# Scan stage of a four-layer tower: TensorE's loop written out, decays issued four slots earlier, rounding moved to ScalarE

### What does this kernel compute?

```python
dt = softplus(dt_low @ dt_w.T + dt_b)
A = -exp(A_log)
def step(h, inps):
    dt_t, B_t, C_t, u_t = inps
    dA = exp(dt_t[:, :, None] * A)
    h = dA * h + dt_t[:, :, None] * B_t[:, None, :] * u_t[:, :, None]
    y = einsum('bdn,bn->bd', h, C_t)
    return h, y
_, ys = scan(step, h0, (dt, Bm, Cm, xc))
y = (ys + D_param * xc) * silu(z)
out = y @ out_w.T
```

### Which lines change?

TensorE's program for the stage is generated tile by tile with no loop; the other engines keep theirs. ScalarE issues the decay of slot j + 4 at slot j, before its other work of the slot. The rounding of 1 + exp(-|x|) is done by two ScalarE operations instead of one on VectorE, and the subtraction that follows moves from GpSimd to VectorE. Semaphores are renamed to match.

```diff
@@ -2146,6 +2146,7 @@
     DEEP = 8
     QUADS = SLOTS // QUAD
     LAG = 6
+    AHEAD = 4
     per_slot = [n for q in range(QUADS) for n in ((1, 1, 1, 2) if q in (2, 3, 4, 5) else (0, 1, 1, 1))]
     due = [list(range(sum(per_slot[:j]), sum(per_slot[:j + 1]))) for j in range(SLOTS)]
     with ExitStack() as ctx:
...
@@ -2325,10 +2326,12 @@
                     nc.vector.scalar_tensor_tensor(out=clip[:, k, :], in0=(ring1 if k else ring0)[:, :], scalar=0.0, in1=mag[:, k, :],
                                                    op0=ALU.max, op1=ALU.add).then_inc(clip_ready, 1)
 
-                def round_off(k, n):
-
-                    wait_reuse(dve, dt_ready, n * 2 + k - 1)
-                    nc.vector.tensor_scalar(rounded[:, k, :], mag[:, k, :], 1.0, 1.0, ALU.add, ALU.subtract).then_inc(rounded_ready, 1)
+                def remainder(k, n):
+
+                    kk = n * 2 + k
+                    dve.wait_ge(rounded_ready, kk + 1)
+                    dve.wait_ge(clip_ready, kk + 1)
+                    nc.vector.tensor_tensor(clip[:, k, :], clip[:, k, :], rounded[:, k, :], ALU.subtract).then_inc(rest_ready, 1)
 
                 def gate(k, n):
                     kk = n * 2 + k
@@ -2360,7 +2363,7 @@
                             silu_u(j // 4, f, 1 - p)
                         if j in (8, 12):
                             clipped(j // 12, f)
-                            round_off(j // 12, f)
+                            remainder(j // 12, f)
                     if exists(n - 1):
                         if j == 12:
                             gate(1, n - 1)
@@ -2378,18 +2381,12 @@
 
             @block.gpsimd
             def _(pool):
-                def remainder(k, n):
-                    kk = n * 2 + k
-                    pool.wait_ge(clip_ready, kk + 1)
-                    pool.wait_ge(rounded_ready, kk + 1)
-                    nc.gpsimd.tensor_tensor(rounded[:, k, :], clip[:, k, :], rounded[:, k, :], ALU.subtract).then_inc(dt_chain, 1)
-
                 def time_step(k, n, p):
                     kk = n * 2 + k
-                    pool.wait_ge(dt_chain, kk + 1)
+                    pool.wait_ge(rest_ready, kk + 1)
                     pool.wait_ge(ln_ready, kk + 1)
                     wait_reuse(pool, decay_ready, (kk - (1 if k == 0 else 3)) * NST)
-                    nc.gpsimd.tensor_tensor(dt[:, k * (1 + p), :], mag[:, k, :], rounded[:, k, :], ALU.add).then_inc(dt_ready, 1)
+                    nc.gpsimd.tensor_tensor(dt[:, k * (1 + p), :], mag[:, k, :], clip[:, k, :], ALU.add).then_inc(dt_ready, 1)
 
                 def scaled_input(k, n, p):
                     kk = n * 2 + k
@@ -2409,8 +2406,6 @@
                 def slot(j, n, p):
                     f = n + 1
                     if exists(f):
-                        if j in (9, 13):
-                            remainder(j // 13, f)
                         if j in (15, 17):
                             time_step(j // 17, f, 1 - p)
                         if j in (16, 19):
@@ -2461,11 +2456,15 @@
                     nc.scalar.activation(mag[:, k, :], (ring1 if k else ring0)[:, :], ACT.Abs).then_inc(mag_ready, 1)
                     act.wait_ge(mag_ready, kk + 1)
                     nc.scalar.activation(mag[:, k, :], mag[:, k, :], ACT.Exp, scale=-1.0).then_inc(exp_ready, 1)
+                    act.wait_ge(exp_ready, kk + 1)
+                    wait_reuse(act, rest_ready, kk - 1)
+                    nc.scalar.activation(rounded[:, k, :], mag[:, k, :], ACT.Copy, bias=1.0).then_inc(plus_ready, 1)
+                    act.wait_ge(plus_ready, kk + 1)
+                    nc.scalar.activation(rounded[:, k, :], rounded[:, k, :], ACT.Copy, bias=-1.0).then_inc(rounded_ready, 1)
 
                 def logarithms(n):
                     for k in range(2):
                         act.wait_ge(clip_ready, n * 2 + k + 1)
-                        act.wait_ge(rounded_ready, n * 2 + k + 1)
                         nc.scalar.activation(mag[:, k, :], mag[:, k, :], ACT.Ln, bias=1.0).then_inc(ln_ready, 1)
 
                 def copy_duT(k, n):
@@ -2493,8 +2492,9 @@
                     if j == 0 and isinstance(n, int) and n == -1:
                         spread(0, 0)
                         tanh_u(0, 0)
-                    if exists(n):
-                        decay(j, n, p)
+                    tile, side = (n, p) if j + AHEAD < SLOTS else (f, 1 - p)
+                    if exists(tile):
+                        decay((j + AHEAD) % SLOTS, tile, side)
                     if exists(n - 1) and j == 20:
                         copy_gated(1, n - 1)
                     if exists(n):
@@ -2687,7 +2687,9 @@
                                 skip_input(back // NST, tile, p if a >= LAG else 1 - p)
                             add_state(back, tile)
 
-                sweep(pe, slot, SLOTS)
+                for n in range(-1, TILES + 1):
+                    for j in range(SLOTS):
+                        slot(j, n, n % 2)
 
 
 NP = NE // 2
```

More of the change, by code:

```diff
@@ L2184, in mamba @@
         names = ("turned xp_ready conv_ready th_ready u_ready z_ready zth_ready zg_ready low_ps low_ready dt_ps mag_ready exp_ready ln_ready "
-                 "clip_ready rounded_ready dt_chain dt_ready du_ready bt_ps bt_ready blocks_written duT_ps duT_ready filled decay_ready "
+                 "clip_ready plus_ready rounded_ready rest_ready dt_ready du_ready bt_ps bt_ready blocks_written duT_ps duT_ready filled decay_ready "
                  "scanned weighted skipped summed gated_done gT_ps gT_ready out_ready h_done c_written setup setup_a zeros_set rows_in").split()
         (turned, xp_ready, conv_ready, th_ready, u_ready, z_ready, zth_ready, zg_ready, low_ps, low_ready, dt_ps, mag_ready, exp_ready, ln_ready,
-         clip_ready, rounded_ready, dt_chain, dt_ready, du_ready, bt_ps, bt_ready, blocks_written, duT_ps, duT_ready, filled, decay_ready,
+         clip_ready, plus_ready, rounded_ready, rest_ready, dt_ready, du_ready, bt_ps, bt_ready, blocks_written, duT_ps, duT_ready, filled, decay_ready,
          scanned, weighted, skipped, summed, gated_done, gT_ps, gT_ready, out_ready, h_done, c_written, setup, setup_a, zeros_set, rows_in) = map(sem, names)
```

### What does the profiler show before the change?

One profiled execution on the slowest core, in us unless ns is written; L12 is line 12 of the kernel. 1 busy time (PEld: TensorE's weight loads), 2 busy tenths in 40 slices (PEclk: granted clock), 3 DMA queues, 4 the chain that ended last, 5 costly groups with the idle time before them and its releaser, 6 DMA issues. The chain is left out here.

```text
span 4871.4 us, 94527 instructions
## 1 busy us (share of the span) xinstructions
PE 3803.1 (78%) x34074; PEld 2313.6 (47%) x34106; DVE 3052.3 (63%) x4044; ACT 2380.3 (49%) x3586; POOL 2384.8 (49%) x2053
## 2 busy tenths in 40 slices
PE   5898888788888788788368777777777777786797
PEld 3566222244444222355246555555555555565232
DVE  3434666577777677565657666667666667676332
ACT  2332545466666344335345555555555555553354
POOL 7511000155555111235658777777777777786100
PEclk9998999899999899889778888888888888887899
DMA  3000000000000000000145555555555555553001
GB/s 78 16 1 10 23 0 0 5 2 2 2 2 2 1 0 0 0 0 1 41 148 186 170 169 173 166 168 173 168 167 178 170 177 169 177 178 122 0 0 35
DMA packets 174751, 374.79 MB, mean 77 GB/s; under 512 B 95708, under 2 KB 104296, under 8 KB 141288
## 3 DMA queue, kind: packets, MB, share of 16 engines
q1 hardware_dynamic: 170344, 365.94, 24.5%
q0 software_dynamic: 4096, 4.20, 0.5%
HBM read 355.32 MB, written 14.75 MB: 76 GB/s over the span
## 5 line engine op out<-in xcount | busy, mean ns | idle before, releaser
L2353 DVE TENSOR_TENSOR_SCAN G_state<-G_decays,G_drive_ps 128x512 f32<-128x512 f32 x1024 | 1178.5, 1203 | 570.2 <-PE G_drive_ps L2630 342.6
L2407 POOL TENSOR_TENSOR G_state<-G_state,G_c_wide 128x512 f32<-128x512 f32 x1024 | 1282.2, 1276 | 484.5 <-DVE G_state L2353 427.8
L2630 PE MATMUL G_drive_ps<-G_diag,G_duT 32*128 32x128 f32 x8192 | 364.1, 319 | 440.5 <-DVE G_state L2353 329.6
L2646 PE MATMUL G_y_ps<-ident,G_state 128*128 128x128 f32 x4096 | 618.1, 299 | 0.9 <-POOL G_state L2407 0.9
L2646 PEld LDWEIGHTS G_y_ps<-ident,G_state 128*128 128x128 f32 x4096 | 515.9, 155 | 145.2 <-issue 102.3
L2630 PEld LDWEIGHTS G_drive_ps<-G_diag,G_duT 32*128 32x128 f32 x8192 | 303.9, 215 | 501.0 <-DVE G_state L2353 349.4
L2488 ACT ACTIVATE G_decays<-G_dt,G_af 128x508 f32<-128x508 f32 x512 | 337.7, 709 | 1.6 <-DVE G_state L2353 1.2
L2488 ACT ACTIVATE G_decays<-G_dt,G_ab 128x508 f32<-128x508 f32 x512 | 332.1, 710 | 0.7
L1226 POOL TENSOR_TENSOR C_e<-C_e 128x512 f32<-128x512 f32 x128 | 162.4, 1269 | 263.0 <-ACT C_e L1286 263.0
L869 DVE TENSOR_TENSOR L0m_hid<-L0m_hid,L0m_cw_ps 128x1024 f32<-128x1024 f32 x128 | 156.2, 1220 | 138.1 <-PE L0m_cw_ps L1008 109.2
L1365 PE MATMUL C_eT_ps<-ident,C_e 128*128 128x128 f32 x1024 | 167.3, 286 | 74.4 <-ACT C_eT L1292 74.4
(11 more groups left out here) (440 smaller groups left out, 7778.2 us busy)
## 6 DMA issues: line engine op xcount, KB each, us to landing
G_c_wide<-G_c_rows SPq DMA_DIRECT2D x256, 1024.0 KB, 5.2
G_diag<-G_blocks SPq DMA_DIRECT2D x256, 256.0 KB, 5.8
h<-in_positions_dram SPq DMA_DIRECT2D x1, 4096.0 KB, 12.9
G_xn_rows<-G_xn_chunk SPq DMA_DIRECT2D x8, 512.0 KB, 2.6
G_xn<-G_xn_rows SPq DMA_DIRECT2D x32, 128.0 KB, 3.9
G_c_rows<-G_low SPq DMA_DIRECT2D x256, 8.0 KB, 3.8
out_dram<-h SPq DMA_DIRECT2D x1, 4096.0 KB
G_blocks<-G_state SPq DMA_DIRECT2D x2, 1056.0 KB
```

The costliest lines, as they stand in the source:

```text
L2353: nc.vector.tensor_tensor_scan(state[:, slot % RING, :], decays[:, slot % DEEP, :, :].rearrange("p g t -> p (g t)"), fed, 0.0, ALU.mult, A ...
L2407: nc.gpsimd.tensor_tensor(here, here, c_wide[:, slot // QUAD % 2, slot % QUAD, :], ALU.mult).then_inc(weighted, 1)
L2630: ins = nc.tensor.matmul(drive_ps[:, g, b * P:(b + 1) * P].rearrange("p (j s) -> p j s", s=QUAD), duT[rows, k, b, :], diag[rows, k, b, :, ...
L2646: ins = nc.tensor.matmul(y_ps[:, k, g * P:(g + 1) * P], state[:, slot % RING, g * P:(g + 1) * P], ident[:, :], start=False, stop=(s == NST ...
```

### What were the times without the change?

| what | value |
|---|---|
| time, median of 3 (range) | 4871.29 us (4862.24 to 4876.28) |
| the profiled execution's own time; its span | 4873.19 us; 4871.4 us |
| first and last scan start | 2484.0 and 4466.2 us |
| busy in the span: TensorE, VectorE, ScalarE, GpSimd | 78%, 63%, 49%, 49% |
| scans (VectorE) | 1024 x 1203 ns; idle before them 342.6 us for TensorE, 227.6 us for ScalarE |
| weighing by C (GpSimd) | 1024 x 1276 ns |
| granted TensorE clock, mean of the span | 0.890 |

### What did the forecast say?

The prediction took a chain of VectorE's four scans and TensorE's refill as the bound. Gains of 107, 180 and 27 us sum to 314 (4,557 us); about 45 come back; it predicted 4,600 us, between 4,530 and 4,700.

### Faster or slower?

Faster: a run takes 6.2% less time than it did.

The changed kernel takes 4,567.69 us (4,566.15 to 4,568.37, 4 runs) against 4,870.64: a ratio of 0.9379, interval 0.9363 to 0.9395, 303 us less. The prediction was 4,600 us with a range of 4,530 to 4,700.

The account below looks back on a forecast made before the run.

Parts of the forecast that it names:

- What bounds the stage: Scan stage: VectorE's four scans per quad, then TensorE's refill of the one drive buffer; undisturbed 52.1 us per tile against 61.9.
- The back edge: TensorE's loop: VectorE stands 9.16 us there against 0.91 inside; writing the loop out gains 13 x 8.25 = 107 us.
- a straight program does not stall: TensorE's written-out program: no instruction stalls expected, as it has no issue wait between 2380 and 2625 us.
- the strongest way to a slower kernel: TensorE's straight program stalls twice per tile, 64 stalls instead of 13: 421 us against 207, about 5,085 us; slower 0.03.
- The decays: VectorE waits 227.6 us for ScalarE's decays; issuing them four slots earlier was taken to gain 180 us.
- The rounding: VectorE swaps a 1,088 ns operation for a subtract priced at 672 ns: 64 x 0.416 = 27 us gained.
- ScalarE's new operations have room: ScalarE's four new copies per tile fit, and should be done just before VectorE asks.
- GpSimd is not the limit: Scan stage: GpSimd is freed of 64 operations, but this was not counted as gain since it does not limit.
- The give-back: About 45 us of gain lost: fills queue behind TensorE's other work, and the broadcast of C has less time.

### Why was the prediction right, and which of its steps were not?

The time, 4,567.69 us, lay in the forecast range and 32 us under the forecast of 4,600. The main cause of the gain is what was named: two waits of VectorE in the scan stage went. Writing out the loop, alone, gave 136 us (4,735.95 us), and the earlier decays gave 113 us more (4,623.02 us with both; alone they gave 88). The remaining 55 us came from the move of the rounding, for a reason that the prediction had ruled out. That the total came so close is partly luck, since all its terms were off and the errors cancelled: 107 + 180 + 27 - 45 was forecast as net gain, 136 + 113 + 55 was measured.

**What bounds the stage: held in part.** The forecast was a chain of four scans and one fill, 52.1 us per tile if nothing disturbs it. After the change a tile takes 52.2 us, and VectorE's wait for decays is 19.8 us instead of 227.6. But the match of the two figures is luck. The 52.1 came from quads 6.51 us apart, and that is not the chain's least time: in the kernel before, the quads at 3294.92 and 3300.94 us start 6.02 us apart, which would be 48.2 us per tile. The distances after the change run from 5.85 to 10.08 us, and GpSimd, which the chain leaves out, is busy or waits for C in 1,627 of the 1,665 us from its first weighing to its last.

**The back edge: the mechanism held, the term was too small.** Priced at 13 x 8.25 = 107 us, it measured 136. VectorE's wait for fills fell by 109 us, as priced. Left out was what follows the stall: TensorE's granted clock fell to 0.50 in the stall (1.2 of 2.4 GHz) and was 0.52 in the next 3 us, so the work that the tile's first activation needs came late too. VectorE's wait for that activation fell from 31 to 14 us, and its wait for decays by another 13 us. That a straight program does not stall held: none of TensorE's matmuls has an issue wait after, and the strongest way to a slower kernel, about 5,085 us by such stalls, did not come about.

**The decays: the wait went, the gain did not follow.** 180 of 227.6 us were counted as gain. With the loop written out the wait fell by 193 us (214 to 21) and the time by 113, while VectorE's wait for fills rose by 82 (234 to 316). The failed step is to take a removed wait as time gained. TensorE adds up states only after GpSimd has weighed them, its weight loads waited 156 us for them in that kernel (54 with the loop alone), and the next fill stands behind those sums in its program.

**The rounding: price and reason both failed.** The subtraction was priced at 672 ns, the duration of VectorE's other two-input operation, which reads PSUM; it measured 1,317 ns, and VectorE got 15 us busier instead of 27 us less busy. That ScalarE's new operations have room was wrong as long as the decays were in their old place: the move alone made the kernel 104 us slower (4,975.87 us), and 74 us of that are waits for decays: the one behind the second pair of new operations grew from 0.49 to some 3 us. No run separates the other 30. With the decays four slots ahead the new operations fit: the changed kernel has them and waits 19.8 us for decays.

**"GpSimd is not the limit": failed.** It was true of the kernel before, where GpSimd waited 428 us for scans. With loop and decays changed it waited 22 us for scans, and its work (1,503 us) and its waits for C (202 us) filled the rest of the 1,729 us from its first weighing to its last. Three kernels show it. Taking the rounding off VectorE and leaving GpSimd as it was gave nothing (4,621.27 against 4,623.02 us). Halving the C transfers, with every engine's work unchanged, gave 73 us (4,549.64), as its waits for C fell by 122 us and those for scans rose by 46. Taking the subtraction off GpSimd and putting it on a VectorE that kept the rounding cost 22 us (4,644.82), as VectorE became the limit: GpSimd then waited 167 us for scans. The whole move relieves GpSimd of 64 operations of 1.3 us and burdens VectorE with only 21 us (82.9 against 61.9), and gives 55.

**The give-back: the place was partly right, the accounting was not.** 45 us were set aside for fills that queue and for C that comes late. GpSimd's wait for C did grow, from 57 to 199 us. But the loss sits inside the decays' term (67 us less than forecast), and the other two terms were 29 and 28 us better than forecast.

What stays open: how far the changed kernel itself would gain from an earlier C was not tried; GpSimd still waits 199 us for it there. A load of C waits for GpSimd to free one of two buffers (the queue that issues the loads stands 1,055 us for weighings there), so a third buffer is one thing to try.

### What carries over to other kernels?

Before a removed wait is counted as gain, ask which engine loses its slack by it: here GpSimd's 428 us of waits for scans were the reserve, and after 249 us of gain they were used up (the other 160 us went into longer waits for C). From then on moving work between engines counts only if the limit is relieved and the next one isn't overloaded: the same move of the rounding was a loss of 104 us in the kernel before and a gain of 55 us with loop and decays changed. An operation should be priced from a row with the same kinds of operands under the same neighbours, not from one with the same name, and by the least, median and most of its row, not by the mean alone.

### What did the runs show of the hardware that was not expected?

**VectorE's subtraction with two SBUF operands depends on GpSimd.** After the change it took 692 / 1,458 / 1,834 ns (least, median, most). VectorE's timeline after, two of them:

```profile
3232.94 1.83 DVE L2334 TENSOR_TENSOR G_clip<-G_clip,G_rounded 128x512 f32<-128x512 f32 x1
...
3290.71 0.69 DVE L2334 TENSOR_TENSOR G_clip<-G_clip,G_rounded 128x512 f32<-128x512 f32 x1
```

GpSimd's timeline around them:

```profile
3228.03 10.32 POOL L2404 TENSOR_TENSOR G_state<-G_state,G_c_wide 128x512 f32<-128x512 f32 x8 [3.35 <-DMA G_c_wide<-G_c_rows]
...
3279.93 10.34 POOL L2404 TENSOR_TENSOR G_state<-G_state,G_c_wide 128x512 f32<-128x512 f32 x8 [3.60 <-DMA G_c_wide<-G_c_rows]
3290.74 9.19 POOL L2404 TENSOR_TENSOR G_state<-G_state,G_c_wide 128x512 f32<-128x512 f32 x7 [0.47 <-DMA G_c_wide<-G_c_rows]
```

The slow one lies within a run of eight weighings, the fast one began at 3290.71 us, when GpSimd had ended its run at 3290.27 and not yet begun the next.

All 64 subtractions of this trace fit one reading: the subtraction waits for the GpSimd operation that it meets. Of the 64, 58 ended 0.55 to 0.59 us after the end of the GpSimd operation that was running when they began, however much of it was left; the five that began while none ran took 0.69 us, and one waited for two (1.83 us). In the kernel with loop and decays changed and both operations on VectorE, the 28 that met none took 0.69 us each and the other 36 some 1.57.

It works the other way too: the weighing that began at 3290.74 us, just behind a subtraction, took 1.80 us, against a median of 1.27. The rounding that left VectorE, with one SBUF operand, behaved alike (416 / 903 / 1,554 ns before), but ended 0.28 us after the GpSimd operation that it met. So beside a busy GpSimd the swap costs some 0.27 us each time, an estimate of 64 x 0.27 = 17 us from these figures; 15 were measured. The operations of the same width with a PSUM operand stay at 0.66 to 0.69 us.

The Trainium skill's page "SBUF — State Buffer" (SBUF: two separate sides) says that VectorE's operations with two SBUF inputs and GpSimd's operations that read SBUF lock one port pair for a whole instruction; the spread here agrees with it.

**A hardware loop's back edge cost TensorE a wait of two parts.** TensorE's timeline before, at one back edge:

```profile
3354.54 1.64 PE L2630 MATMUL G_drive_ps<-G_diag,G_duT 32*128 32x128 f32 x18 [4.79 <-issue]
3359.75 1.23 PE L2630 MATMUL G_drive_ps<-G_diag,G_duT 32*128 32x128 f32 x14 [3.57 <-issue]
```

It waited 4.79 and 3.57 us here (5.91 and 1.97 at another) for nothing that the profile names. In all a back edge cost some 10.4 us of time (136 us by 13). The Trainium skill's page "Advanced Engine Details and Errata" (Control Flow Timing) gives an unconditional branch as some 51 ns; the measured wait at this loop, two tiles long, is far longer. The trace hints at the loading of instructions in the first part: at all 13 back edges one transfer of 16 KB on the instruction queue starts 2.0 to 2.8 us into the first wait, and the whole kernel makes 256 such transfers where the one with the loop written out makes 223. That the wait is for this transfer is not shown, and in the second part none starts.
